# Five homes for sums of weights, earlier block copies, gathers between weight loads and a fourth kept block of y in a Strassen FFN

## The edit

Sums get five homes: four blocks of `w_stage` and `sums` (`SUM_HOMES`); the first eight halves use four of them, the others rotate over three. Sums are stored and tested in groups given by `SUMS_AT`. The copies of the plain blocks to `prep` move from SyncE at the start of chunk 1 to ScalarE's queue after tile 8 of chunk 0. SyncE loads the first slots' weights before it waits for all sums. In a fast chunk, mix weights and adapter gathers are issued in small groups between the reloads. ScalarE copies a fourth block of y, `y12s`, and the differences read SBUF only. Three down projections move between fills.

```diff
+    SUMS_AT = {0: (0, 1, 2), 1: (3,), 2: (4, 5, 6), 3: (7,), 4: (8, 9), 5: (10, 11), 6: (12, 13), 7: (14, 15),
+               8: (16, 17), 9: (18, 19), 10: (20, 21)}
     def sums_at(i):
-        return (2 * i, 2 * i + 1)
+        return SUMS_AT[i]
...
+        Y_BLOCKS = ((y11s, 0, 0), (y12s, 0, 1), (y22s, 1, 1), (y21s, 1, 0))
...
+        SUM_HOMES = tuple((3, 4, 0, 1)[half % 4] if half < SUMS_FIRST else (2, 3, 4)[(half - SUMS_FIRST) % 3]
+                          for half in range(HALF_TILES))
         def half_sums(half):
-            return (sums[:] if half % 2 else w_stage[:, 3, :]).rearrange("p (x t) -> p x t", t=P)
+            home = SUM_HOMES[half]
+            return (sums[:] if home == 4 else w_stage[:, home, :]).rearrange("p (x t) -> p x t", t=P)
+        def homes_kept(home, until):
+            return 16 * sum(1 for half in range(until) if SUM_HOMES[half] == home)
...
-            sp.dma_start(prep[:, :, 0:2, :].rearrange("p i x t -> p i (x t)"), ffn0_w[:, :, 0, :]).then_inc(a_kept, 16)
-            sp.dma_start(prep[:, :, PROD - 1, :], ffn0_w[:, :, 1, W:D]).then_inc(a_kept, 16)
             steady(1, False)
...
-            for n in range(2):
-                sp.wait_ge(sums_kept[n], TILES * 16)
-            for s in range(2):
-                load_part(s, True)
-                load_part(s, False)
+            for home in range(5):
+                sp.wait_ge(sums_kept[home], homes_kept(home, 8))
+            load_part(0, True)
+            load_part(0, False)
+            load_part(1, True)
+            for home in range(5):
+                sp.wait_ge(sums_kept[home], homes_kept(home, HALF_TILES))
             def fast(c, last):
                 more = (lambda s, first: None) if last else (lambda s, first: reload(c, s, first))
+                if not last:
+                    sp.wait_ge(mix_done, (c + 1) * KD)
+                    load_rows(c + 1)
+                    load_mix_weights(c + 1, slice(0, 2))
+                sp.wait_ge(seven_done, seven(c, 0, 1))
+                load_part(1, False)
                 reload(c, 0, True)
                 if not last:
-                    sp.wait_ge(mix_done, (c + 1) * KD)
-                    load_mix(c + 1)
+                    load_mix_weights(c + 1, slice(2, 5))
                 reload(c, 0, False)
+                if not last:
+                    load_mix_weights(c + 1, slice(5, NB))
                 reload(c, 1, True)
                 reload(c, 1, False)
+                reload(c, 2, True)
                 sp.wait_ge(h_done, c * KD)
-                load_own(c, slice(0, HALF))
-                reload(c, 2, True)
-                load_own(c, slice(HALF, NB))
+                load_own(c, slice(0, 2))
                 reload(c, 2, False)
+                load_own(c, slice(2, 3))
                 reload(c, 3, True)
+                load_own(c, slice(3, 5))
                 reload(c, 3, False)
+                load_own(c, slice(5, 6))
+                store_one(c - 1, 0)
                 more(4, True)
-                store(c - 1)
+                load_own(c, slice(6, NB))
+                for m in range(1, KD):
+                    store_one(c - 1, m)
                 more(4, False)
...
                 more(5, True)
-                more(5, False)
...
                 elif s == MIX_SLOT + 1 and not last:
-                    pe.wait_ge(y_sum_done, pieces(4, c + 1, 2))
-                    pe.wait_ge(y_kept, pieces(3, c + 1, 1))
+                    pe.wait_ge(y_kept, pieces(4, c + 1, 2))
...
-                slot(c, 2, exact, downs(c, SLOTS[1], False, (0, 1, 3, 3, 1)))
-                slot(c, 3, exact, downs(c, SLOTS[2], False, (0, 0, 2, 4, 2)))
+                slot(c, 2, exact, downs(c, SLOTS[1], False, (0, 1, 3, 2, 2)))
+                slot(c, 3, exact, downs(c, SLOTS[2], False, (0, 1, 2, 3, 2)))
...
+                if i == 8:
+                    act.dma_start(prep[:, :, 0:2, :].rearrange("p i x t -> p i (x t)"), ffn0_w[:, :, 0, :]
+                                  ).then_inc(a_kept, 16)
+                    act.dma_start(prep[:, :, PROD - 1, :], ffn0_w[:, :, 1, W:D]).then_inc(a_kept, 16)
             y_high(1, mix_psum)
             chunk(1)
-            for e in range(3):
-                keep_block(FAST, e, True)
-            for x in Y_ORDER:
+            keep_block(FAST, 0, True)
+            keep_block(FAST, 1, True)
+            operand_high(FAST, 0, True)
+            keep_block(FAST, 2, True)
+            keep_block(FAST, 3, True)
+            for x in Y_ORDER[1:]:
                 operand_high(FAST, x, True)
...
-                    dve.tensor_tensor(y12_11, y_psum(naive, 0, 1), y11s, ALU.subtract
-                                      ).then_inc(y_sum_done, 1)
+                    dve.wait_ge(y_kept, pieces(4, c, 2))
+                    dve.tensor_tensor(y12_11, y12s, y11s, ALU.subtract).then_inc(y_sum_done, 1)
...
-                if half >= 2:
-                    pool.wait_ge(half_tested, half - 1)
-                    pool.wait_ge(sums_kept[half % 2], (half // 2) * 16)
+                home = SUM_HOMES[half]
+                before = [n for n in range(half) if SUM_HOMES[n] == home]
+                if before:
+                    pool.wait_ge(half_tested, before[-1] + 1)
+                    pool.wait_ge(sums_kept[home], homes_kept(home, half))
+                elif home == 2:
+                    pool.wait_ge(xa_lo_done, 1)
+                    pool.wait_ge(xa_top_done, 1)
```

More of the change, by code:

```diff
@@ L216, in adaln_ffn_kernel @@
         a_kept = sem("a_kept")
-        sums_kept = [sem(f"sums_kept{i}") for i in range(2)]
+        sums_kept = [sem(f"sums_kept{i}") for i in range(5)]
         first_part_in = [sem(f"first_part_in{i}") for i in range(2)]
@@ L362, in adaln_ffn_kernel @@
         y11s, y21s, y22s, y12_11 = (halves(h[:, n, :]) for n in range(4))
-        y22_12 = halves(w_stage[:, 3, :])
+        y12s = y22_12 = halves(w_stage[:, 3, :])
         y_t2, y_t4 = y11s, y22_12
+        Y_BLOCKS = ((y11s, 0, 0), (y12s, 0, 1), (y22s, 1, 1), (y21s, 1, 0))
         Y_OPERAND = (y11s, y22_12, y_t2, y21s, y12_11, y22s, y_t4)
@@ L421, in load_mix, with load_mix_weights @@
                 load_rows(c)
-                for j in range(NB):
+                load_mix_weights(c, slice(0, NB))
+            def load_mix_weights(c, which):
+                for j in range(which.start, which.stop):
                     load_mix_weight(sp, c, j)
@@ L452, in load_own, with store_one @@
                                  .rearrange("r t d -> r (t d)"), rows_of[:, D:]).then_inc(b_own_in, 16)
+            def store_one(c, m):
+                sp.wait_ge(out_done, KD * c + m + 1)
+                sp.dma_start(out[m * P:(m + 1) * P, tok(c)], xc[:, m, :]).then_inc(stored[m], 16)
             def store(c):
                 for m in range(KD):
-                    sp.wait_ge(out_done, KD * c + m + 1)
-                    sp.dma_start(out[m * P:(m + 1) * P, tok(c)], xc[:, m, :]).then_inc(stored[m], 16)
+                    store_one(c, m)
             def load_tile(i):
@@ L845, in slot @@
                     pe.wait_ge(silu_done, silus(c, s, -1))
-                    pe.wait_ge(y_sum_done, pieces(4, c, 2))
-                    pe.wait_ge(y_kept, pieces(3, c, 3))
+                    pe.wait_ge(y_kept, pieces(4, c, 4))
                 elif s == 2:
@@ L859, in slot @@
                 elif s == MIX_SLOT + 1 and not last:
-                    pe.wait_ge(y_kept, pieces(3, c + 1, 3))
+                    pe.wait_ge(y_kept, pieces(4, c + 1, 4))
                 else:
@@ L1133, in keep_sums @@
                 act.dma_start(prep[:, tile, 2:PROD - 1, k * P:(k + 1) * P], half_sums(half)
-                              ).then_inc(sums_kept[half % 2], 16)
+                              ).then_inc(sums_kept[SUM_HOMES[half]], 16)
             def x1_high_one(c, m):
@@ L1144, in keep_p0 @@
                     act.wait_ge(silu_done, silus(c, s, 0))
-                    act.wait_ge(y_sum_done, pieces(4, c, 2))
-                    act.wait_ge(y_kept, pieces(3, c, 3))
+                    act.wait_ge(y_kept, pieces(4, c, 4))
                 elif s == 2:
@@ L1149, in keep_p0 @@
                 elif s == MIX_SLOT + 1 and not last:
-                    act.wait_ge(y_sum_done, pieces(4, c + 1, 2))
-                    act.wait_ge(y_kept, pieces(3, c + 1, 3))
+                    act.wait_ge(y_kept, pieces(4, c + 1, 4))
                 else:
@@ L1187, in keep_block @@
             def keep_block(c, e, naive):
-                act.wait_ge(mix_done, c * KD + (2 if e == 0 else KD))
+                act.wait_ge(mix_done, c * KD + (2 if e < 2 else KD))
                 if e == 0:
                     act.wait_ge(q_done, 2 * (c - 1))
-                to, of = ((y11s, (0, 0)), (y22s, (1, 1)), (y21s, (1, 0)))[e]
-                act.activation(to, y_psum(naive, *of), ACT.Copy).then_inc(y_kept, 1)
+                if e == 1 and naive:
+                    act.wait_ge(half_tested, HALF_TILES)
```

(30 more changed lines are left out.)

## The computation

```python
# x: 64 batches x 64 channels x 512 tokens-features, f32
w = weights[itok_B_1_198]                       # a 64 x 64 mix per batch
y = einsum('bct,bcd->bdt', x, w)
g = einsum('th,ih->ti', y, gate_w) * gate_s     # ternary weights, 1408 x 512
u = einsum('th,ih->ti', y, up_w) * up_s
x = x + (einsum('ti,hi->th', silu(g) * u, down_w) * down_s)
h = einsum('btd,od->bto', x, W) + adapter_delta(x, A[idx], Bm[idx], scalings[idx])
q_x = clip(round(h / s), -128, 127) * s         # s = absmax over features / 127, per token
q_w = ternary(weight)                           # round(w / alpha) in -1..1, times alpha
x = x + einsum('bsi,oi->bso', q_x, q_w) + bias
```

## Baseline

| | |
|---|---|
| time before, median of 3 | 735.38 us (728.77 to 738.07) |
| the profiled execution, its own time | 731.78 us |
| its span | 729.9 us |
| TensorE busy | 667.6 us (91%) |
| VectorE, ScalarE, GpSimd busy | 452.7, 293.8, 65.8 us |
| TensorE busy from 95 to 105 us, granted clock | 1.53 us, 0.71 |
| DMA share from 95 to 105 us | 1.07 |
| largest queue of SyncE | 114722 packets, 115.44 MB, 52.2% of the DMA engines |

### Its profile

One profiled execution on the slowest core, in us unless ns is written; L12 is line 12 of the kernel. 1 busy time (PEld: TensorE's weight loads), 2 busy tenths in 40 slices (PEclk: granted clock), 3 DMA queues, 4 the chain that ended last, 5 costly groups with the idle time before them and its releaser, 6 DMA issues.

```text
span 729.9 us, 12603 instructions
## 1 busy us (share of the span) xinstructions
PE 667.6 (91%) x4004; PEld 575.2 (79%) x4004; DVE 452.7 (62%) x639; ACT 293.8 (40%) x529; POOL 65.8 (9%) x124
## 2 busy tenths in 40 slices
PE   7999959798999879998999979998999989999996
PEld 4888848567988669886898869986898878988774
DVE  4876825585638466375663866646674766638566
ACT  4653311123533255232653336433463326533442
POOL 2100422744000000000000000000000000000000
PEclk9999979999999999999999999999999999999999
DMA  7785693555525863258651678427762487416612
GB/s 246 252 296 124 146 299 64 124 186 188 204 89 123 267 216 125 93 121 264 213 200 31 126 254 277 154 32 187 251 253 95 103 242 253 136 33 131 213 53 57
DMA packets 126938, 122.64 MB, mean 168 GB/s; under 512 B 76818, under 2 KB 92578, under 8 KB 126642
## 3 DMA queue, kind: packets, MB, share of 16 engines
q1 hardware_dynamic: 114722, 115.44, 52.2%
q10 hardware_dynamic: 12080, 6.62, 3.1%
q0 software_dynamic: 96, 0.05, 0.0%
HBM read 106.61 MB, written 19.79 MB: 173 GB/s over the span
## 4 chain that ended last, share of the span: by engine, by line
PE 68%; DMA 7%; issue 6%; DVE 6%; SPq 4%; POOL 3%; ACT 3%; ACTq 0%; DVEq 0%; POOLq 0%
PE banks L828 26%; PE acc L649 16%; PE banks L649 5%; DMA ffn<-prep 4%; PE banks L698 4%; PE banks L699 3%; PE banks L700 3%; PE banks L598 3%; PE banks L738 2%; DMA prep<-sums 2%; PE banks L710 2%; DMA prep<-w_stage 1%; SPq L444 1%; SPq L449 1%; PE banks L730 1%
## 5 line engine op out<-in xcount | busy, mean ns | idle before, releaser
L649 PE MATMUL acc<-hid_hi,ffn 128*128 128x512 f32 x352 | 140.8, 400 | 1.3 <-DVE hid_lo L1370 1.3
L649 PE MATMUL acc<-hid_lo,ffn 128*128 128x512 f32 x352 | 138.6, 394 | 0.0
L828 PE MATMUL banks<-ffn 128*128 128x256 f32 x792 | 111.0, 288 | 14.5 <-DVE w_stage L1402 7.4
L828 PEld LDWEIGHTS banks<-ffn 128*128 128x128 f32 x792 | 106.2, 195 | 22.7 <-ACT h L1192 8.4
L828 PEld LDWEIGHTS banks<-y_lo,ffn 128*128 128x128 f32 x528 | 71.9, 193 | 30.9 <-issue 17.8
L828 PE MATMUL banks<-y_lo,ffn 128*128 128x256 f32 x528 | 77.4, 288 | 20.2 <-DMA ffn<-prep 15.6
L1167 ACT ACTIVATE gated<-banks,vecs 128x256 f32<-128x256 f32 x132 | 56.2, 472 | 61.2 <-PE banks L828 57.5
L649 PEld LDWEIGHTS acc<-hid_hi,ffn 128*128 128x128 f32 x352 | 66.6, 189 | 12.5 <-DVE hid_lo L1370 2.1
L649 PEld LDWEIGHTS acc<-hid_lo,ffn 128*128 128x128 f32 x352 | 66.5, 189 | 9.5
L1370 DVE SCALAR_TENSOR_TENSOR hid_lo<-gated,vecs,hid_hi 128x512 fp32r<-128x512 f32 x68 | 48.8, 749 | 38.4 <-ACT hid_hi L1184 38.3
L828 PE MATMUL banks<-y_hi,ffn 128*128 128x256 f32 x528 | 70.5, 285 | 0.2
(11 more groups left out here) (183 smaller groups left out, 967.6 us busy)
## 6 DMA issues: line engine op xcount, KB each, us to landing
ffn<-prep SPq DMA_DIRECT2D x30, 1024.0 KB, 6.4
ffn<-prep SPq DMA_DIRECT2D x30, 768.0 KB, 5.0
xc<-x_cols SPq DMA_DIRECT2D x32, 256.0 KB, 5.6
b_own<-b_split SPq DMA_DIRECT2D x128, 64.0 KB, 2.3
out<-xc SPq DMA_DIRECT2D x32, 256.0 KB, 4.6
xr<-x_rows SPq DMA_DIRECT2D x7, 1024.0 KB, 7.1
a_own<-a_split SPq DMA_DIRECT2D x64, 64.0 KB, 2.5
xc<-ffn_w SPq DMA_DIRECT2D x4, 768.0 KB, 5.7
```

The source lines that it names most:

```text
L649: mm = pe.matmul(psum, lhs[k][exact], part if exact else part.bitcast(F32), start=first and k == 0 and part is hi[k], stop=last and k == n ...
L828: mm = pe.matmul(psum[:, j * W:(j + 1) * W], w if exact else w.bitcast(F32), y if exact else y.bitcast(F32), start=first and j == 0 and k ...
```

## Forecast, written ahead of the run

The prediction took TensorE to bound the kernel, busy 667.6 of 729.9 us. Terms of 8.5 + 2 + 2.5 + 14 + 6 + 2 = 35 us, less about 1, took 735.4 to 701 us; range 692 to 712 us.

## Measured

New time over old: 0.9661, so faster.

The changed kernel takes 708.84 us (median of four, 707.45 to 711.56). The kernel before took 736.73 us in the same rounds (728.77 to 739.99). The ratio is 0.9661 with a 95% interval of 0.9574 to 0.9747. The profiled execution of the changed kernel took 707.45 us.

What follows compares the result with a forecast made beforehand.

Steps and rivals of the forecast that it cites:

- Reloads between gathers: Fast chunks: with gathers laid between reloads, weights land before their use; 14 of 15.6 us of TensorE waits go.
- A copy of y's fourth block in place of a wait for a difference: Five chunks: bank 0 comes free after a copy, not a subtraction; 6 of 7.4 us of waits go.
- moved down projections: TensorE's waits behind `hid`: the moved down projection gives 2 of 4.5 us.
- Five homes and early copies in chunk 1: Second chunk: nearly all of an 8.5 us wait goes, and 2 us more because the clock need not fall.
- Slot 0 loaded before it is wanted: Ahead of the first Strassen product: sums finish earlier, the product waits only for four copies; 2.5 of 3.0 us go.
- The strongest way to end slower: Early copies meet chunk 0's gathers; later, slot 0 comes late, 5 us in six chunks; about 742 us; slower 0.01.

## Afterwards

### Why the prediction was right about the total, and wrong about chunk 1

The main cause of the measured 28 us is the order on SyncE's queue in the fast chunks. With that order alone in the kernel before, the time was 714.45 us against 733.93 us: 19.5 us less. Once in each fast chunk a product had waited for weights whose loads stood behind 24 adapter gathers. Those waits were 15.6 us in total and are all gone, and the clock that had fallen behind the first two of them (0.89 granted over 15 us) stays up.

Step by step:

- Reloads between gathers, forecast 14 us. The mechanism was right and the size too small. The six fast chunks took 516.5 us before and 498.9 us with the order alone, 17.7 us less: the 15.6 us of waits went, one wait at the second turn of the loop grew from 3.7 to 5.8 us, and the remaining 4.2 us are no wait but work that ran faster. The term left out the clock behind the waits. It was granted at 0.66 from 245 to 250 us and at 0.80 and 0.85 from 335 to 345 us before, and at 1.00 at these places with the new order; my estimate from these shares is 3.5 of the 4.2 us.
- A copy of y's fourth block in place of a wait for a difference, and moved down projections, forecast 6 and 2 us. In the changed kernel the waits went from 7.4 to 1.1 us and from 4.5 us to none, and a single 0.3 us wait per chunk came. On top of the order these edits are worth 5.6 us by the medians (714.45 and 708.84 us, from different rounds) and 8.6 us by the traces (the fast chunks fell from 498.9 us to 490.3 us). Alone in the kernel before they are worth 3.2 us (730.75 us), not clear of no change: the waits for reloads grew from 15.6 to 16.9 us, that at the loop's second turn from 3.7 to 5.9 us, and the granted clock fell to 0.89 behind the reload wait in five chunks of six, not in two. The terms were about right only because the other edit came with them.
- Five homes and early copies in chunk 1, forecast 8.5 us and 2 us of clock. This step failed. The 8.5 us wait went, but one of 5.0 us came ahead of the adapter, and three more of 4.5, 2.1 and 2.0 us stand where there were 1.9 and 0.2; the clock was still granted at only 0.66 from 95 to 105 us (0.71 before). The error was to treat the earlier copies as free, and to think them needed. They moved 4.2 MB just when SyncE stored the split adapters and waited for the stores: these landed after 11.6 and 13.0 us in place of 3.4 and 4.1 us, and the adapter gathers of chunk 0 left 10 to 11 us later. With the copies put back behind the gathers, and the homes kept, the kernel took 699.52 us; the 8.5 us wait stayed away and the clock stayed at 1.00 from 85 to 120 us. Its first Strassen product started 7.2 us sooner than before the change and 8.7 us sooner than in the changed kernel: the first is what the other edits of chunk 1 bring together, the second is the price of the early copies.
- Slot 0 loaded before it is wanted, forecast 2.5 us. This failed as well. The sums were to finish earlier; in the changed kernel the last one was done 1.8 us later than before (174.55 us in place of 172.78), and the wait before the first Strassen product is 2.8 us in place of 3.0. From the second half of the mix (the matmuls ahead of this product) to the product it took 6.65 us in place of 6.92. That wait was named after a VectorE row, and I took it to be the weights. With the loads held back as before but all else changed, in one run, GpSimd made the last three sums without a gap and the product started about 1 us sooner, so the early loads and the last stores of sums pay for each other. Without the wait for the flag of the sums' test, also in one run, the product came 1.4 us sooner after the mix. What holds the rest stays open.
- The strongest way to end slower named early copies against the gathers of chunk 0. That did happen, and cost 8.7 us once. The second half of it, late weights for slot 0 in each fast chunk, priced at 5 us in each of six, did not: no wait for weights is left. The 742 us named for this case does not follow from its terms: six times 5 us on top of 735 us would be 765 us, and on top of 701 us would be 731 us.

In sum the forecast was 22 us for the fast chunks and 12 us net for the rest; measured were 26.3 us gained and 2.0 us lost by the marks of the two traces. The profiled execution of the kernel before took 731.78 us, some 5 us under the median of 736.73 us, so the traces show less gain than the medians. The fast chunks gave some 4 us more than forecast and the rest 14 us less. That these errors partly cancel is luck, and it is why 701 us lies only 7.8 us below the measured 708.84 us.

The Trainium skill, in "TensorE: Matmul & The Clock Gate", section "HAM oscillation", tells of a kernel whose wait for data in every turn makes the clock fall again in every turn. The trace of the kernel with the y edits alone agrees in five chunks of six, with 0.89 granted behind the wait. That of the kernel before agrees in two of six only: behind the other four waits, of 1.5 to 2.9 us, it shows 1.00. The changed kernel, with no such wait, shows 1.00 from 352 to 595 us.

The Trainium skill, in "DMA: Bandwidth & Descriptors", section "Issuing engines are not separate DMA queues", says that transfers of all issuing engines run interleaved on the same 16 DMA engines. The traces agree: on ScalarE's queue the copies still made SyncE's adapter stores three times as slow (11.6 and 13.0 us in place of 3.4 and 4.1).

### What to carry to other kernels

Where one queue issues both many small gathers and the weights of the next stage, lay the weights at the points where their buffers come free and put the gathers between them; price the wait with the clock that falls behind it. Before a large copy is moved to an "idle" earlier place, list who waits there for a small transfer to land: the copy costs what they wait, on whatever queue it stands. And where a chunk has several waits, an edit that removes some of them may bring little while the longest stays, as the y edits did here (3.2 us alone, 5.6 to 8.6 us on top of the order).

### What the runs showed of the hardware that I had not expected

- A gather's issue on SyncE's queue took 6.71 and 6.66 us when two copies of 2.8 and 1.4 MB had just been issued on that queue, against 0.5 to 0.6 us elsewhere. In the kernel before, the load of x's rows behind the same copies took 7.39 us to issue, and 8.90 us in the kernel with the copies put back; without copies ahead of it, 0.42 us in the changed kernel. So the copies hold up the engine that issues, not only the data.
- TensorE waits once, for nothing that the profile shows, where the loop of the fast chunks begins its second turn: 3.70 us before, 5.57 us in the changed kernel, 5.3 to 5.9 us in the six others. It does not come back in later turns. What it is stays open.
- The kernel before spreads over 728.5 to 739.2 us in 13 executions, the kernel with the order alone over 714.0 to 716.1 us in four. Executions of the kernel before at 729.75 and 738.58 us had mean granted clocks of 0.979 and 0.969, so the clock behind the reload waits may be the reason; no run tried it.
